# Making the second layer's modulation and the folded weights inside the first stage, on one core

## The edit

The prologue keeps the masks, the loads of the first stage's weights, and one of the six modulation products (scale and shift ahead of time_mix). Its loads are split over two issuing engines, SyncE and ScalarE, and the first two tiles of x are loaded in it. Everything else becomes one more chain, prepare, at the end of the first stage's turns: loads behind the tiles of x, products and turns on TensorE in turns 0 to 3, evictions on ScalarE, gates and folds on VectorE in turns 0 to 4, a few sums on GpSimd. The raw weights lie in memory that later holds y and the experts' weights; the products use PSUM banks 2 to 7, which the levels and the output then wait for in their first tile. The gates take four instructions instead of five.

```diff
+def alloc_prepare(nc, ctx, m):
...
+    q = m.prep = Memory()
+    parts = 6 * KH
+    q.wmod = [m.y[:, TILES - (l + 1) * parts:TILES - l * parts, :].rearrange("p (k n) c -> p k (n c)", k=KH)
+              for l in range(2)]
+    q.sc = sb("sc", [P, 2, KH, BATCH])
+    spare = m.w1[:, :, :].rearrange("p k (a n) -> p (k a) n", a=2)
+    q.big, q.sign = (spare[:, i, :].rearrange("p (a c) -> p a c", a=2) for i in range(2))
+    q.cb = spare[:, 2, :].rearrange("p (l k s) -> p l k s", l=2, k=KH)
+    q.lnbb = spare[:, 3, 0:CH].rearrange("p (k s) -> p k s", k=KH)
+    q.wor, q.wfr, q.wvr, q.w0r = (m.w2[:, KH * i:KH * (i + 1), :] for i in range(4))
...
+def load_x(sp, m, a, t):
+
+    for b in range(BATCH):
+        sp.dma_start(m.x[b * STEPS:(b + 1) * STEPS, t, :], a["L0_attn_query"][b, t * STEPS:(t + 1) * STEPS, :])\
+          .then_inc(m.prep.x_loaded[t % 4], 16)
...
-                for l, name in enumerate(("L0_wmod", "L1_wmod")):
-                    load(wmod[l][:, :, :], halves(a[name]), loaded_mod)
-                for i, x in enumerate("xwkvr"):
-                    load(m.maa[:, i, :], per_channel(a["L0_attn_time_maa_" + x]))
...
-                load(uaT[:, :], a["L0_ffn_up_aux"].rearrange("o u -> u o"))
...
-                sp.wait_ge(made, 1)
-                for f in range(MIXES):
-                    load(m.mw2[f * MIX:(f + 1) * MIX, f, :], a["L0_attn_time_maa_w2"][f, :, :])
...
+                sp.dma_start(q.wmod[0][:, :, 0:2 * CH], halves(a["L0_wmod"])[:, :, 0:2 * CH]).then_inc(wmod_in, 16)
+                load_x(sp, m, a, 0)
+                sp.dma_start(m.mw1[:, :, :], halves(a["L0_attn_time_maa_w1"])).then_inc(loaded, 16)
+                sp.dma_start(m.wv[:, :, :], halves(a["L0_attn_W_v"])).then_inc(wv_in, 16)
+                sp.dma_start(m.dw1[:, :, :], halves(a["L0_attn_time_decay_w1"])).then_inc(loaded, 16)
+                sp.dma_start(m.dw2[:, :], a["L0_attn_time_decay_w2"]).then_inc(loaded, 16)
+                sp.dma_start(m.wr[:, :, :], halves(a["L0_attn_W_r"])).then_inc(loaded, 16)
+                load_x(sp, m, a, 1)
...
-            act.wait_ge(loaded_mod, 16 * (2 * BATCH + 2))
-            act.activation(ec[:, :, :, :], cT[:, :, :, :], ACT.Exp, scale=-1.0).then_inc(s_act, 1)
+            with nc.allow_non_contiguous_dma(reason="a few vectors, once"):
+                for i, x in enumerate("xwkvr"):
+                    act.dma_start(m.maa[:, i, :], per_channel(a["L0_attn_time_maa_" + x])).then_inc(loaded, 16)
+                act.wait_ge(c_in, 16 * 2 * BATCH)
+                act.activation(ec[:, :, :, :], cT[:, :, :, :], ACT.Exp, scale=-1.0).then_inc(s_act, 1)
+                act.wait_ge(made, 2)
+                for f in range(MIXES):
+                    act.dma_start(m.mw2[f * MIX:(f + 1) * MIX, f, :], a["L0_attn_time_maa_w2"][f, :, :])\
+                       .then_inc(loaded, 16)
+                act.dma_start(m.decay[:, :], per_channel(a["L0_attn_time_decay"])).then_inc(loaded, 16)
+                act.dma_start(m.wk[:, :, :], halves(a["L0_attn_W_k"])).then_inc(loaded, 16)
+                act.dma_start(m.bonus[:, :], per_channel(a["L0_attn_time_faaaa"].rearrange("h i -> (h i)")))\
+                   .then_inc(loaded, 16)
...
-            dve.wait_ge(loaded, all_loaded)
...
+            dve.wait_ge(wv_in, 16)
...
-            dve.wait_ge(s_pe, 7)
-            marks["d1"] = then(dve.tensor_copy(d1[:, :], m.bank[6][0:RANK, 0:CH]))
-            dve.wait_ge(s_pe, 8)
-            marks["r1"] = then(dve.tensor_copy(r1[:, :], m.bank[7][0:UDIM, 0:CH]))
-            n = KH * BATCH
-            then(dve.tensor_copy(m.cm[:, 0, :, :].rearrange("p k b -> p (k b)"), m.bank[7][:, CH:CH + n]))
-            then(dve.tensor_scalar_add(m.cm[:, 1, :, :].rearrange("p k b -> p (k b)"), m.bank[7][:, CH + n:CH + 2 * n],
-                                       1.0))
-            for l in range(2):
...
+            dve.wait_ge(s_pe, 1)
+            then(dve.tensor_copy(m.mod[0][:, 0, :], m.bank[0][:, 0:CH]))
+            then(dve.tensor_scalar_add(m.mod[0][:, 1, :], m.bank[0][:, CH:2 * CH], 1.0))
+            dve.wait_ge(loaded, 16 * LOADS)
...
-            for l in range(2):
-                for i in range(3):
-                    for k in range(KH):
-                        mm = pe.matmul(m.bank[3 * l + i][:, :], cb[:, l, k, :], wmod[l][:, k, 512 * i:512 * i + 512],
-                                       start=(k == 0), stop=(k == KH - 1))
-                    mm.then_inc(s_pe, 1)
...
+                mm = pe.matmul(m.bank[0][:, :], q.cb[:, 0, k, :], q.wmod[0][:, k, 0:2 * CH], start=(k == 0),
+                               stop=(k == KH - 1))
...
+            def loads(first, last):
+                for t in range(first, last):
+                    if begun(t, S):
+                        sp.wait_ge(x_loaded[t % S], t // S * 32)
+                    load_x(sp, m, a, t)
+
+            loads(2, 4)
+            with nc.allow_non_contiguous_dma(reason="a few vectors and small weights, once"):
+                sp.dma_start(q.wmod[0][:, :, 2 * CH:6 * CH], halves(a["L0_wmod"])[:, :, 2 * CH:6 * CH])\
+                  .then_inc(q.mod0_in, 16)
+                for dst, src in ((q.lnw[:, :], per_channel(a["L0_attn_ln_w"])),
+                                 (q.lnb[:, :], per_channel(a["L0_attn_ln_b"])),
+                                 (q.down[:, :], a["L0_ffn_lora_down"].rearrange("r d -> d r")),
+                                 (q.upT[:, :], a["L0_ffn_lora_up"].rearrange("u r -> r u")),
+                                 (q.aux[:, :], a["L0_ffn_down_aux"]),
+                                 (q.uaT[:, :], a["L0_ffn_up_aux"].rearrange("o u -> u o")),
+                                 (q.wor[:, :, :], halves(a["L0_attn_W_o"]))):
+                    sp.dma_start(dst, src).then_inc(q.small_in, 16)
+                loads(4, 6)
+                sp.dma_start(q.wmod[1][:, :, :], halves(a["L1_wmod"])).then_inc(q.mod1_in, 16)
+                for dst, src in ((q.wvr[:, :, :], halves(a["L1_attn_Wkv"][CH:2 * CH, :])),
+                                 (q.wfr[:, :, :], halves(a["L0_ffn_W"])),
+                                 (q.w0r[:, :, :], halves(a["L1_attn_W0"]))):
+                    sp.dma_start(dst, src).then_inc(q.turn_in, 16)
+                for dst, src in ((m.bf[:, :], a["L0_ffn_b"].partition_broadcast(P)),
+                                 (m.bv[:, :], a["L1_attn_bkv"][CH:2 * CH].partition_broadcast(P)),
+                                 (m.bg[:, :], a["L1_ffn_bg"].partition_broadcast(P)),
+                                 (q.eta[:, :], a["L1_attn_eta"].partition_broadcast(P)),
+                                 (m.wg[:, :, :], halves(a["L1_ffn_Wg"]))):
+                    sp.dma_start(dst, src).then_inc(q.bias_in, 16)
+            loads(6, TILES)
...
+            def prepare(t, slot, turn):
+                yield 9
+                if t == 1:
+                    pool.wait_ge(*QA("mod02", 0))
+                    pool.tensor_scalar(m.mod[0][:, 4, :], m.mod[0][:, 4, :], 1.0, None, ALU.add)\
+                        .then_inc(QP["one0"], 1)
+                    pool.wait_ge(q.bias_in, 80)
+                    pool.wait_ge(*QD("gate0", 0))
+                    pool.tensor_tensor(m.bf[:, :], m.bf[:, :], m.mod[0][:, 5, :], ALU.mult).then_inc(QP["bf"], 1)
+                if t == 3:
+                    pool.wait_ge(*QA("mod12", 0))
+                    for n, i in enumerate((1, 4)):
+                        pool.tensor_scalar(m.mod[1][:, i, :], m.mod[1][:, i, :], 1.0, None, ALU.add)\
+                            .then_inc(QP[f"one{n + 1}"], 1)
+
+            unrolled_pipeline([(levels(1), 3), (levels(0), 2), (mix, 1), (norm, 0), (prepare, 0)], TILES, S)
...
+            def gates(l):
+
+                g = m.mod[l][:, 2:6:3, :]
+                dve.wait_ge(*QA(f"mod{l}2", 0))
+                dve.scalar_tensor_tensor(q.big[:, :, :], g, -1.0, g, ALU.mult, ALU.max).then_inc(QD[f"size{l}"], 1)
+                dve.tensor_scalar(q.sign[:, :, :], g, 0.0, 0.5, ALU.is_ge, ALU.subtract).then_inc(QD[f"sign{l}"], 1)
+                dve.wait_ge(*QD(f"size{l}", 0))
+                dve.tensor_scalar(q.big[:, :, :], q.big[:, :, :], 0.25, 2.0, ALU.max, ALU.mult)                   .then_inc(QD[f"big{l}"], 1)
+                dve.wait_ge(*QD(f"big{l}", 0))
+                dve.tensor_tensor(g, q.sign[:, :, :], q.big[:, :, :], ALU.mult).then_inc(QD[f"gate{l}"], 1)
+
+            def prepare(t, slot, turn):
+                if t == 0:
+                    yield 22
+                    for k in range(KH):
+                        for b in range(BATCH):
+                            last = dve.tensor_scalar(q.cb[:, 1, k, b * STEPS:(b + 1) * STEPS], q.ones[:, 0:STEPS],
+                                                     q.sc[:, 1, k, b:b + 1], None, ALU.mult)
+                    last.then_inc(QD["cb"], 1)
+                    for n, (dst, order) in enumerate(((m.later, ALU.is_gt), (m.earlier, ALU.is_lt))):
```

(214 more changed lines are left out.)

119 lines of the change are left out of this document (15 added, 104 removed).

## The program it belongs to

```python
mod = (silu(L0_c) @ L0_wmod).reshape(2, 6, 1, -1)
sa, ca, ga, sb, cb, gb = mod[:, 0], ..., mod[:, 5]
ga = (2 * (ga >= 0) - 1) * maximum(abs(ga), 0.25)      # gb alike
h = layernorm(x) * (1 + ca) + sa
x = x + ga * time_mix(h)                # RWKV-6 recurrence, then W_o
h = layernorm(x) * (1 + cb) + sb
x = x + gb * (h @ W.T + b + h @ (up_aux @ (lora_up @ (lora_down @ down_aux))).T)
mod = (silu(L1_c) @ L1_wmod)...         # the same six vectors, layer 1
x = x + ga * online_linear(layernorm(x) * (1 + ca) + sa)   # W0, Wkv, eta: a gradient step per token
x = x + gb * moe(layernorm(x) * (1 + cb) + sb)             # 8 experts, top 2, capacity 1229
```

## Where the time went without the edit

| | before |
|---|---|
| median of three executions | 1509.64 us (1508.1 to 1510.98) |
| profiled execution, its own time | 1512.22 us |
| span of the profile | 1510.4 us |
| TensorE matmul busy | 1284.3 us, 85% |
| VectorE busy | 1047.0 us, 69% |
| ScalarE busy | 646.2 us, 43% |
| GpSimd busy | 752.1 us, 50% |
| mean granted TensorE clock | 0.935 |

### One profiled run, no edit

How to read it: one execution, slowest core, us unless ns; L and a number is a source line. 1 busy time by engine, 2 the same in 40 slices (tenths; PEclk the granted TensorE clock), 3 DMA queues, 4 the chain that set the end, 5 groups by cost and what they waited for, 6 DMA issues and landing times. The chain is left out here.

```text
span 1510.4 us, 33399 instructions
## 1 busy us (share of the span) xinstructions
PE 1284.3 (85%) x12579; PEld 1155.8 (77%) x12579; DVE 1047.0 (69%) x2978; ACT 646.2 (43%) x1770; POOL 752.1 (50%) x1036
## 2 busy tenths in 40 slices
PE   3589999999999668888878888639999999999996
PEld 1477777877777547777777777428999999999995
DVE  3668888888888557877877877425767667667664
ACT  0024444444444325545545544215544545445451
POOL 0034444444444334546656654564475565665652
PEclk9579999999999769999999999759999999999998
DMA  7120000000000110000101100112334334434332
GB/s 154 30 83 3 2 3 2 3 2 2 2 3 2 40 49 18 22 22 22 22 15 26 26 15 23 25 49 60 79 74 99 74 78 102 75 78 99 50 47 25
DMA packets 77340, 60.59 MB, mean 40 GB/s; under 512 B 37338, under 2 KB 71678, under 8 KB 77182
## 3 DMA queue, kind: packets, MB, share of 16 engines
q1 hardware_dynamic: 57214, 37.33, 9.6%
q0 software_dynamic: 19968, 21.14, 8.8%
HBM read 38.44 MB, written 19.99 MB: 39 GB/s over the span
## 5 line engine op out<-in xcount | busy, mean ns | idle before, releaser
L1850 ACT ACTIVATE d_hid<-bank,expert_b 128x246 f32<-128x246 f32 x320 | 131.7, 463 | 215.7 <-PE bank L1881 211.2
L1719 POOL DMA_INDIRECT out<-d_res,d_who x80 | 130.0, 1625 | 159.1 <-DVE d_res L1807 134.0
L1779 DVE TENSOR_TENSOR d_hid_lower<-d_hid,d_hid_upper 128x492 fp32r<-128x492 f32 x160 | 103.5, 675 | 126.1 <-ACT d_hid_upper L1842 126.1
L1881 PE MATMUL bank<-d_xg_upper,d_w_upper 128*128 128x246 f32 x640 | 180.4, 282 | 8.7 <-DVE d_xg_lower L1770 5.2
L1899 PE MATMUL bank<-d_w_upper,d_hid_upper 128*123 128x256 f32 x640 | 183.0, 286 | 0.0
L1881 PE MATMUL bank<-d_xg_lower,d_w_upper 128*128 128x246 f32 x640 | 180.1, 281 | 0.0
L1899 PE MATMUL bank<-d_w_lower,d_hid_upper 128*123 128x256 f32 x640 | 179.9, 281 | 0.0
L1881 PE MATMUL bank<-d_xg_upper,d_w_lower 128*128 128x246 f32 x640 | 179.7, 281 | 0.0
L1899 PE MATMUL bank<-d_w_upper,d_hid_lower 128*123 128x256 f32 x640 | 179.2, 280 | 0.0
L582 POOL TENSOR_TENSOR a_xf<-a_xf,a_hT 128x256 f32<-128x256 f32 x128 | 86.5, 697 | 122.1 <-DVE a_xf L643 122.1
L599 POOL TENSOR_TENSOR a_kq<-a_kq,a_tot 128x128 f32<-128x128 f32 x192 | 88.9, 475 | 94.8 <-PE bank L841 94.3
(11 more groups left out here) (293 smaller groups left out, 3496.8 us busy)
## 6 DMA issues: line engine op xcount, KB each, us to landing
expert_w<-in_L_ffn_W SPq DMA_DIRECT2D x16, 1024.0 KB, 5.3
x_stream<-in_L_attn_query SPq DMA_DIRECT2D x64, 64.0 KB, 2.3
out<-b_x SPq DMA_DIRECT2D x64, 64.0 KB, 4.6
normed<-y_stream SPq DMA_DIRECT2D x64, 64.0 KB
wmod<-in_L_wmod SPq DMA_DIRECT2D x2, 1536.0 KB, 8.3
d_who<-lists,get POOLq DMA_INDIRECT x80, 2.5
d_rows<-normed,d_who POOLq DMA_INDIRECT x80, 2.8
out<-d_res,d_who POOLq DMA_INDIRECT x80
```

The lines of the kernel that those rows point to most:

```text
L1719: pool.indirect_dma_start(out=out[:, :], out_offset=bass.IndirectOffsetOnAxis(ap=token(n, i), axis=0), in_=res[n % 2][:, i, :], in_offset= ...
L1779: dve.tensor_tensor(hs[slot % 2][1][:, fs, :], hid[:, fs, :], hs[slot % 2][0][:, fs, :], ALU.subtract).then_inc(HD[f"lower{j}"], 1)
L1850: act.activation(hid[:, f, :], m.bank[1 + j][:, (f % 2) * GROUP:(f % 2 + 1) * GROUP], ACT.Gelu_apprx_tanh, bias=m.b1[s][:, f:f + 1]).then_ ...
L1881: last = pe.matmul(m.bank[1 + f // 2][:, (f % 2) * GROUP:(f % 2 + 1) * GROUP], w1[w][:, k, f * P:(f + 1) * P], xg[slot % 2][x][:, k * GROU ...
```

## Expected

Nothing overlaps where the change acts: the first stage waits for the whole preparation. 46 us off the front, about 26 us added to turns 0 to 3: -20 us, so 1490 us, between 1479 and 1501.

## Measured

The edit saved 1.6% of the run time.

The changed kernel takes 1485.69 us (median of four, 1484.8 to 1486.97) against 1508.87 us (median of four, 1506.01 to 1510.98) for the kernel before: ratio 0.9843, 95% interval 0.9826 to 0.9861, so 23 us or 1.6% faster. The spans of the two profiles differ by 25.8 us: the profiled execution of the kernel before took 1512.22 us, a little more than the timed ones, that of the kernel after 1486.37 us.

A forecast was written before the change was run, and what follows sets the result against it.

The forecast's parts named there:

- The front: Preparation ahead of the first stage: shortened, so that the first statistics start near 20.5 us, 46 us earlier.
- The moved TensorE work: End of turns 0 to 3: 27.6 us of preparation products move there, in order, passed by TensorE before the next turn.
- The two deductions: Turns 0 to 3, TensorE: 4 us off for matmuls at the full clock, 5 us off for idle time they fill.
- the second reason: Turns 0 to 3: moved matmuls fill idle time of TensorE, 5 us taken off.
- The turned load: Element-wise turned load of up_aux, behind which the second layer's weights now queue: adds 4 us to the first turns.
- VectorE's waits: First turns: VectorE waits behind TensorE, adding 3 us.
- bad case: First turns: 27.6 us at half clock, turned load stops TensorE 12 us, VectorE's waits 8 us; 48 us back, about 1512 us.

## Afterwards

### Why the prediction was right: an earlier start by 47 us, of which the first turns give 22 us back

The prediction said that the kernel would become some 20 us faster, 1490 us; it became 23 us faster, 1485.69 us against 1508.87 us. The main cause is the overlap: the first stage started 47.08 us earlier (its first statistics at 19.42 instead of 66.50 us), and its first six turns, which carry the moved work, took 94.80 instead of 72.92 us. The second stage thus began 25.06 us earlier in the two traces, whose spans differ by 25.8 us, so nearly nothing was gained behind it. With the same moved preparation run in one piece ahead of turn 0, the first statistics came at 62.80 us and the kernel took 1505.07 us, 4.5 us less than the kernel before; the rest of the gain needs the overlap.

- **The front, forecast as 46 us earlier: right, 47.08 us.** It sums from four pieces of the two traces: VectorE is through the masks 13.0 us earlier (14.97 instead of 27.95 us), because the exponential waits for the small vectors instead of for both modulation weights (8.6 us of it), constants are made in that wait, and two masks moved out; the wait of 11.2 us for all loads is gone; the 23.9 us from there to the last vector operation ahead of the stage became 2.4 us; and the first tile of x lies ready (1.4 us).
- **The moved TensorE work, forecast as 27.6 us in order on the path: right in kind, 23.1 us.** It fills no idle time. With the five modulation products computed twice, TensorE's busy time in the six turns grew by 6.80 us, the turns by 6.72 us, and idle time stayed (17.00 against 17.08 us).
- **The two deductions, 4 us for moved matmuls at the full clock and 5 us for idle time that they fill: the sum of 9 us was near by luck, for the second reason was wrong.** TensorE's idle time grew by 4.36 us instead of shrinking. What came off is the clock: the moved products took 23.1 instead of 27.6 us, and the stage's own products in these turns 5.6 us less than before (busy time grew by 17.52 us for 23.1 us of moved work), 10.1 us in all. The prediction had left the stage's own products out of that term, although the row of the kernel before showed a granted clock of 0.52 over 21 us of the first turns. The kernel before with unused products of the same number and widths at the same places bears it out: 18.2 us of added products made the six turns only 7.96 us longer, with idle time almost unchanged (11.87 against 12.72 us), a granted clock of 0.94 instead of 0.82, and so 9.3 us less for the old products. Counting the time at the lower clock level half, the stage's own products need 50.7 us in the kernel before, 51.0 us in the changed one and 51.1 us in that run, so the clock accounts for what they gained.
- **The turned load, forecast to cost 4 us: nothing on TensorE.** The load of up_aux still held the next issue for 10.62 us, but it ran beside turns 0 and 1, and the first product that needs that group of loads, at 42.54 us, followed the stage's own product without a wait. The one late load, that of the biases, held only GpSimd, for 10.0 us; VectorE waited 3.98 us behind that, while TensorE was at the moved products of the same turn until 51.1 us.
- **VectorE's waits, forecast as 3 us: 4 us, of another kind.** The turns 4 and 5 took 30.76 instead of 26.74 us. With VectorE's last part (2.8 us of instructions) moved from turn 4 to turn 20, they took 26.75 us, and the two turns at the new place 7.0 us more than steady ones. VectorE's work was not free in either place, and TensorE's clock fell behind it: it was 0.89 in turn 5 of the changed kernel, 1.00 there once the part was moved, and 0.71 in the turn behind the new place.

So the return was 27.6 us, less 10.1 us by the clock, and 4.4 us of added idle time, 3.5 us of it in turns 4 and 5: 21.9 us. The forecast of 26 us differs from it by the turned load's 4 us; its other errors nearly cancel, which is luck too. Its bad case took 27.6 us as the price of the moved work at half clock. That was too low, since most of the modulation products in it had run at the full clock (granted 0.89 in that window). Of the 23.1 us that the moved products took, 9.5 us were at the lower level; with these counted half the work is 18.4 us at full clock, so an estimate for all of it at half clock is 37 us.

Two questions stay open. The unused products alone gave back 8.0 us where the change gave back 21.9 us; the rest, 8.7 us of TensorE's busy time and 5.2 us of its idle time, came with the moved loads, evictions and vector work, which were not run one by one. And whether the clock gain could be had without moved work is not shown: unused products ahead of the first stage, in the kernel before, left it at 1509.53 us, and ahead of it in the changed kernel gave 1490.5 us, but in neither did the clock stay up through the turns, so they tell little of its worth.

### What to carry to other kernels

Work that only a later stage reads can be paid in the pipeline's first turns instead of ahead of them. Where TensorE sets those turns, as here, do not expect its idle time to hide the moved products; expect back their time, less what they save by bringing the clock up (18.2 us of products cost 7.96 us when added alone), and the waits of the other engines. It was still only a part of the time that the preparation took in one piece (43.4 us in one piece with TensorE busy for 25.3 us of it; 21.9 us when spread). Price TensorE's first turns at the granted clock that they have, for moved and old products alike. A part on another engine is not free because that engine is idle for a share of the turn: 2.8 us of VectorE cost 4 us in turn 4 and 7 us in turn 20; whether an earlier turn would have hidden it was not run.

### What the runs showed of the hardware

TensorE's busy time and its granted clock did not go together in these runs. In the kernel before it was busy for 18.07 of 21.00 us at a granted clock of 0.52, nearly all of it at the lower level (1.2 GHz), and in the kernel before with unused products ahead of the stage the clock was 0.50 through a turn in which TensorE was busy for 8.52 of 10.70 us. In the changed kernel it was 0.50 in turn 0 and 0.83 in turn 1, in which 512-column products ran back to back for 6.71 us. With unused products of the same widths added to the kernel before, it was 0.50 for the first 9.29 us of the stage and at the upper level (2.4 GHz) from there on, instead of after 25.79 us. The Trainium skill, page "TensorE: Matmul & The Clock Gate", Part 1, section "What's actually happening", says that "the default state is throttled, and activity releases the throttle". The traces agree where the 512-column products ran back to back; in the first two stretches, of the kernel before without and with products ahead of the stage, TensorE was busy for most of the time and the clock stayed at the lower level. What made the difference is not shown.

In these runs a delay by VectorE in a full turn cost TensorE more than its own length: behind 2.8 us of VectorE's work in turn 20 the granted clock was 0.71 for one turn, and the two turns lost 7.0 us.
